# A bias product over 128 rows instead of 64, and two image loads moved around the stores of the last output quarter

**Profile.** One profiled execution on the slowest core, in us unless ns is written; L12 is line 12 of the kernel. 1 busy time (PEld: TensorE's weight loads), 2 busy tenths in 40 slices (PEclk: granted clock), 3 DMA queues, 4 the chain that ended last, 5 costly groups with the idle time before them and its releaser, 6 DMA issues.

```text
span 2894.8 us, 56335 instructions
## 1 busy us (share of the span) xinstructions
PE 2841.5 (98%) x20372; PEld 2651.9 (92%) x20372; DVE 2093.7 (72%) x3578; ACT 1551.3 (54%) x2779; POOL 538.9 (19%) x738
## 2 busy tenths in 40 slices
PE   7999999999899999999989999999998999999999
PEld 6999999998799999999879999999987999999997
DVE  7777777687777777768777777776877777776676
ACT  5555555534555555553465555555345555555534
POOL 3354002360200000236020000023502000011350
PEclk9999999999999999999999999999999999999999
DMA  2200000101200000010120000001011000000101
GB/s 84 78 8 8 0 0 0 57 1 37 80 1 0 0 0 0 0 56 1 40 77 1 0 0 0 0 0 56 1 61 57 1 0 0 0 0 0 56 1 59
DMA packets 22741, 59.64 MB, mean 21 GB/s; under 512 B 1890, under 2 KB 4196, under 8 KB 21348
## 3 DMA queue, kind: packets, MB, share of 16 engines
q1 hardware_dynamic: 22628, 58.14, 5.8%
HBM read 37.36 MB, written 20.77 MB: 20 GB/s over the span
## 4 chain that ended last, share of the span: by engine, by line
PE 90%; DVE 6%; issue 2%; ACT 2%; DMA 0%; DVEq 0%; ACTq 0%; SPq 0%; POOL 0%; POOLq 0%
PE ps L428 17%; PE ps L430 17%; PE ps L429 17%; PE ps L352 8%; PE ps L359 7%; PE ps L340 7%; PE ps L342 6%; PE ps L341 6%; DVE mx L1002 1%; PE ps L470 1%; ACT qk L744 1%; PE ps L346 1%; DVE vlo L972 1%; PE ps L414 1%; PE ps L365 1%
## 5 line engine op out<-in xcount | busy, mean ns | idle before, releaser
L972 DVE TENSOR_TENSOR ring<-ps,ring 128x512 fp32r<-128x512 f32 x1084 | 740.0, 683 | 585.0 <-ACT ps L824 568.2
L428 PE MATMUL ps<-vhi,ring 128*128 128x258 f32 x4096 | 1160.5, 283 | 0.3
L430 PE MATMUL ps<-vhi,ring 128*128 128x258 f32 x4096 | 1157.3, 283 | 0.0
L429 PE MATMUL ps<-vlo,ring 128*128 128x256 f32 x4096 | 1153.0, 281 | 0.0
L823 ACT ACTIVATE ring<-ps 128x512 fp32r<-128x512 f32 x1024 | 613.7, 599 | 842.4 <-PE ps L352 842.4
L429 PEld LDWEIGHTS ps<-vlo,ring 128*128 128x128 f32 x4096 | 775.7, 189 | 45.0
L428 PEld LDWEIGHTS ps<-vhi,ring 128*128 128x128 f32 x4096 | 777.0, 190 | 35.9 <-DVE stage L1070 6.1
L430 PEld LDWEIGHTS ps<-vhi,ring 128*128 128x128 f32 x4096 | 776.4, 190 | 0.0
L824 ACT ACTIVATE ps<-ps 128x512 f32<-128x512 f32 x1024 | 607.3, 593 | 0.0
L996 DVE TENSOR_REDUCE mx<-ps 128x1 f32<-128x512 f32 x896 | 591.6, 681 | 0.8 <-PE ps L359 0.8
L352 PE MATMUL ps<-qk 128*128 (+1 forms) x1024 | 414.0, 405 | 8.3 <-DVE ring L972 5.9
(11 more groups left out here) (232 smaller groups left out, 3914.0 us busy)
## 6 DMA issues: line engine op xcount, KB each, us to landing
image<-x SPq DMA_DIRECT2D x32, 512.0 KB, 4.5
out<-stage SPq DMA_DIRECT2D x64, 256.0 KB, 2.2
vhi<-d_store SPq DMA_DIRECT2D x4, 1952.0 KB, 7.5
vlo<-d_store SPq DMA_DIRECT2D x4, 1952.0 KB, 12.7
stage<-weights SPq DMA_DIRECT2D x4, 488.0 KB, 3.5
d_store<-whi SPq DMA_DIRECT2D x1, 1952.0 KB, 6.1
d_store<-wlo SPq DMA_DIRECT2D x1, 1952.0 KB, 12.4
stage<-weights SPq DMA_DIRECT2D x6, 288.0 KB, 3.0
```

What stands on the lines that cost most here:

```text
L428: pe.matmul(ps[:, qt, 0:VC], hi, vhi_t[:, t, :], start=(t == 0), stop=False)
L429: pe.matmul(ps[:, qt, 0:C], hi, vlo_t[:, t, :], start=False, stop=False)
L430: last = pe.matmul(ps[:, qt, 0:VC], lo, vhi_t[:, t, :], start=False, stop=(t == NT - 1))
L972: return dve.tensor_tensor(o, a, f(b_), ALU.subtract)
```

**Starting point.**

| | us |
|---|---|
| measured time, median of 3 runs | 2896.76 (2893.91 to 2897.35) |
| the profiled execution's own time | 2896.53 |
| its span in the trace | 2894.8 |
| TensorE (PE) busy | 2841.5 (98%) |
| VectorE (DVE) busy | 2093.7 (72%) |
| ScalarE (ACT) busy | 1551.3 (54%) |
| GpSimd (POOL) busy | 538.9 (19%) |
| bias product, L494, 32 times | 0.381 each |
| load of 512 columns, 512 KB, 32 times, issue to landing | 4.5 each |
| store of 512 columns, 256 KB, 64 times, issue to landing | 2.2 each |

**Reference program.**

```python
# layer 0
xf = x.reshape(b, c, n)
q = wq @ xf + bq;  k = wk @ xf + bk;  v = wv @ xf + bv      # 32, 32 and 256 channels
attn = softmax(einsum('bdi,bdj->bij', q, k))
x = einsum('bcj,bij->bci', v, attn) + x
# layer 1
x1, x2 = x[:, :128], x[:, 128:]
q_l, k_l, v_l = (conv2d(x1, w, bias, pad=1) * BNS for w, bias in ((wq, bq), (wk, bk), (wv, bv)))   # 3x3
q_h = spectral_transform(x2, w_st1, w_stfu, w_st2) * BNS
k_h, v_h = (conv2d(x2, w, bias, stride=2, pad=1) * BNS for w, bias in ((wk2, bk2), (wv2, bv2)))
attn_h = upsample2x(channel_attn(q_h, k_h, v_h, temperature))
attn_l = channel_attn(q_l, k_l, v_l, temperature)
out = conv2d(concat([attn_h, attn_l], 1), w_out, b_out)     # 1x1
```

**Modification.** The bias product takes all 128 rows of `sel` and `bias_qk` instead of rows 0 to 63. In the order of SyncE, the first load of the next image's second 1024 columns now stands ahead of the last quarter's four stores, behind a wait for the end of the upsampling, and the second load right behind these stores. The loads of the third and fourth 1024 columns follow as they did.

```diff
                 store(b, 1)
                 load(b + 1, 0, (1,))
                 store(b, 2)
+                sp.wait_ge(up_d, 1 + (b + 1) * (4 * UP_STEPS))
+                apart(sp)
+                load(b + 1, 1, (0,))
                 store(b, 3)
-                for c2 in range(1, NCH // 2):
+                load(b + 1, 1, (1,))
+                for c2 in range(2, NCH // 2):
                     load(b + 1, c2)
...
                 if kind == "qk":
                     if m == 1:
-                        pe.matmul(o, sel[0:64, :], bias_qk[0:64, :], start=True, stop=False)
+                        pe.matmul(o, sel[:, :], bias_qk[:, :], start=True, stop=False)
```

**Outcome.** New time over old: 0.9952, so close to no change.

The changed kernel takes 2881.02 us (median of 5 runs, 2880.83 to 2884.09) against 2896.32 us for the kernel before; the ratio is 0.9952, with a 95% interval of 0.9938 to 0.9965. It is 15.3 us faster. The span of the profiled execution went from 2894.8 to 2879.2 us, 15.6 us less. Beside the experiments the kernel before was run 16 more times; one execution fell into a slow state (3899.21 us, granted clock 0.65) and is left out, and the median of the other 15, 2896.38 us, is what the experiments are compared with.

The account below looks back on a forecast made before the run. The prediction took TensorE to set the time in the unit stage. It summed 10 us (bias product), 3.4 us (load waits) and 1.5 us (clock) to 15 us less than 2896.8, predicting 2882 us, range 2876 to 2889.

Parts of the forecast that it names:

- The break around the bias product: Unit stage: the 64-row product breaks TensorE's stream, 0.74 us for three starts worth 0.36; 0.38 us saved 32 times, 12.2 us.
- The discount for VectorE: Unit stage: VectorE, busy 17.51 of 20 us, takes some of the 12.2 us as waits; 10 us counted.
- The load's wait: Between images: ScalarE's split copy waits three times for the next image's load, 3.4 us on the path, gone when issued earlier.
- two drops of the clock: Behind the longer stalls between images: granted clock 0.82 and 0.68, worth 0.9 and 1.6 us; about half back, 1.5 us.
- The rival's bound: Break not due to rows; load delays output slots up to 4.5 us at three boundaries: about 2907 us; chance slower 0.02.
- The bias part: Unit stage: gain from the bias product on 128 rows, counted as 10 us.
- the transitions: Between images: 3.4 us of load waits and 1.5 us of clock, 4.9 us in the forecast.

Follow-up runs that it names:

- run 16: Not a label, but part of "was run 16 more times": the kernel before, unchanged, repeated beside the experiments; median of 15, one slow execution left out, 2896.38 us.

**Why the prediction was right.**

**The main cause.** The kernel is faster by 15.3 us because of two independent savings. In the unit stage, where TensorE's stream of 128-row matmuls sets the time (busy for 20.00 of 20 us, before and after), each of 32 bias products on 64 rows broke the stream (in the timeline of the second one 0.74 us for three starts, 0.36 us on 128 rows). On 128 rows the stretch from the first bias product of an image to its last output evacuation fell from 171.6 to 169.4 us, 8.7 us over four images; with this part alone the kernel took 2887.21 us against 2896.38 us. At the three transitions to the next image ScalarE's copy no longer waits for a load, and TensorE's clock no longer drops behind the output stage (1.00 over 20 us behind all three images, 0.91 before behind two); the stretches fell by 5.4 us in the profiled pair, and with this part alone the kernel took 2889.77 us.

**The break around the bias product was foreseen, with its cause.** The prediction read 0.74 us for three starts worth 0.36 us and put it down to the 64 rows. The distances became 0.12, 0.11 and 0.13 us. Two runs pin the cause down: a product on 96 rows also flows at 0.12 us, and a second 64-row product behind the first adds 0.12 us and no second price. It is the change from 128 to 64 rows and back that costs 0.38 us: at each change the next weight load started 0.31 to 0.33 us after the one before it, instead of 0.12 us. Between the starts of the matmuls it is 0.21 us on the way in and 0.31 us on the way out where 0.12 us is the pace, and none of it for 96 rows. Why the weight load is held back at such a change, no run shows.

**The discount for VectorE was in the right direction and a little small.** Of 32 x 0.38 = 12.2 us the prediction counted 10 us; 8.7 us arrived. Between the fifth and the sixth bias product of each image the distance is 18.30 us before and 18.27 us after: a chain of VectorE ends last there, and TensorE's gap at its end grew from 0.48 to 0.84 us. With the bias product left out altogether it grew to 0.97 us. That is nearly one whole saving of 0.38 us lost per image, 1.4 us of the 3.5 us that are missing from 12.2. In the first image the first three distances between bias products shrank by 0.2 to 0.3 us instead of 0.38 us; what takes the rest was not isolated.

**The load's wait was on the path.** The prediction counted the 3.4 us by which ScalarE's copy waited. In the changed kernel the copy waits for nothing, and TensorE's longest wait for VectorE at the first transition fell from 3.2 to 0.9 us. In all 18 transitions of six traces TensorE's wait is 0.9 us plus the copy's wait, so the whole of it was on the path. But 3.4 us was the value of one execution: with the loads in their old place it was 2.1 us in the kernel with only the 128 rows, and 2.3, 2.4 and 3.5 us in the kernels with 96 rows, with the product issued twice and without it. Issued ahead of four stores the load is no longer waited for, at the price of 0.4 us in the stores' median time to landing (2.6 us, 2.2 before). No engine's work waited for that: only SyncE did, at the end of the kernel, 1.5 us both before and after.

**The clock came back right after the output stage, and this term was sized by luck.** The prediction priced two drops of the clock behind the copy's wait at 0.9 and 1.6 us and counted half, which it gave as 1.5 us; half of 2.5 us is 1.25. The first price was too low, since its window of 5 us began in the middle of the drop: the granted clock was 0.60 in the 2 us before and 0.54 in the first 2 us of it. Over 20 us, at a mean of 0.91, each of the two drops was worth about 1.8 us of full clock. Both stayed away, not half of them. What a drop costs in time is less than that: between transitions that differ in it the estimate is about 1.1 us, 2.2 us for two.

With the load in its old place TensorE waited 1.1 to 3.2 us at the transitions. Of 15 such transitions 9 dropped, all after waits of 1.33 us or more; but three waits of 1.41 to 1.48 us passed without a drop, so no sharp line was found. With 0.9 us of wait all 6 transitions kept a granted clock of 1.00 over the 20 us. In the third transition of the kernel before, the granted clock was 0.71 from 2183 to 2185 us, 0.50 from 2185 to 2187 us and 0.94 in the 2 us after, a mean of 0.91 over the 20 us.

A second drop comes later, where the projections end, and its size varies: the mean over 30 us was 0.83 or 0.89, 5.1 or 3.3 us of full clock. The change didn't touch it: with the loads moved alone both sizes occurred. It goes with the one transition that got longer, the second, from 546.4 to 546.9 us though it lost 0.4 us of load wait. In the profiled execution of the kernel before this transition had the small second drop and no first one, so that there was no clock to win back; in the changed kernel it had the larger second drop, which in the kernel with the loads moved alone made a transition 1.1 us longer.

**The rival's bound.** The strongest way to a slower kernel was that the load would hold back the stores and so the freeing of the output slots. Stores did land later, by 0.4 us in the median, but ScalarE's 64 evacuations waited for TensorE alone, 19.6 us after and 19.5 us before. With the loads moved alone the stretch to the last evacuation is 171.7 us, as before.

**Part of the agreement is luck.** The profiled spans differ by 1.4 us in the first 558 us, where no changed work lies; the granted clock there was 0.94 and 0.83 in two stretches of 30 us before, 1.00 and 0.89 after. The bias part was forecast at 10 us and gave 8.7 us in the profiled pair and 9.2 us in the timed runs with 128 rows alone; the transitions, 4.9 us in the forecast, gave 5.4 us in the profiled pair and 6.6 us in the timed runs with the loads moved alone. The one error is too high and the other too low, and the sum lands within 1 us.

**What to carry to other kernels.**

In a dense stream on 128 rows keep small products out of the 64-row shape, which cost 0.38 us each here: give them operands that are zero in the spare rows and take 96 or 128, which here cost the same 0.12 us per product of 256 columns. Read the starts, not the durations: 0.38 us against 0.28 us of duration tells little, 0.74 us for three starts against 0.36 us tells the price. A load that the next stage needs first belongs ahead of stores that nobody waits for: here 3.4 us of waits for it went. And a shorter stall can return more than its own length, where the clock was seen to fall behind it: with the loads moved alone the three transitions lost 5.5 us.

**What was not expected of the hardware.**

- The price of a 64-row product belongs to the pair of changes: one product costs 0.38 us beyond its pace, two in a row the same 0.38 us. The distances within the pair are 0.21, 0.23, 0.20 and 0.22 us.
- The product on 96 rows kept the pace of one on 128: 0.12 us from start to start, without a break.
- At the moment its number of rows changed, TensorE didn't load the next weights ahead: weight loads were 0.31 to 0.33 us apart, and 0.11 us apart between two products on 64 rows.
- Small differences in TensorE's stall went with the clock's drop behind the output stage: no drop in 9 transitions with a TensorE wait of 0.9 to 1.2 us, 9 drops in the 12 with 1.3 us or more. The three without waited 1.41, 1.44 and 1.48 us, longer than one of 1.33 us with a drop.
- A drop worth 1.8 us of full clock cost the transition about 1.1 us, an estimate from the lengths of 14 transitions.
